# First-layer products for 111 graphs beside the Householder iterations, a split product with W1, and a transposed order in the second layer

## The edit

Three things. One: 111 graphs instead of 58 go beside the Householder iterations, one in each from the fifth on. In each such iteration TensorE does three of the four chunks of one graph's product with W1, then the next graph's transposes, and the fourth chunk after the three products of the Householder step; ScalarE does one graph's worth of all five operations. The other 17 graphs go into the six sweeps beside the pivots, and the 24 sweeps of the rounds hold none. The wait for the weights moves from before the first iteration to the fifth. Two: in the rounds a few counting steps sit some ticks later. Three: in the main loop an item of the second layer is transposed (h), multiplied by W1, copied (hw1) and then multiplied by U, and its transposed copy is made after the second of the four exponentials of the item two before it; the product with W2 moves behind the transposes of the probabilities and the product with UTI ahead of the key's; VectorE pools phi before g, and in first-layer items before its half of the normalisation.

```diff
-        BESIDE = N // 2 - 2
+        LATE = 4
+        BESIDE = N - 2 - LATE - 3
         AHEAD = 16 * (GRAPHS // SLOTS)
 
+        def beside_sweeps(k):
+
+            first = BESIDE + 3 * (k - ROUNDS * SWEEPS_ROUND)
+            return [g for g in range(first, first + 3) if BESIDE <= g < GRAPHS]
+
         def beside_sweep(k, g):
 
-            for place in range(3):
-                graph, i = BESIDE + 3 * k + place, g - (15 + 12 * place)
-                if graph < GRAPHS and 0 <= i < 12:
-                    return graph, i
-            return None, None
+            for place, graph in enumerate(beside_sweeps(k)):
+                if 0 <= g - (15 + 12 * place) < 13:
+                    yield graph, g - (15 + 12 * place)
...
-            def times_W1(g):
+            def times_W1(g, part):
 
                 pe.wait_ge(S["phTs"], g + 1)
-                for c in range(NC):
+                for c in part:
                     last = mm(b_f[0:N, bank(g):bank(g) + HID], aggT[:, g % 2, c * N:(c + 1) * N], w[0]["W1"][:, c, :],
                               start=(c == 0), stop=(c == NC - 1))
-                last.then_inc(S["phw"], 1)
-
-            pe.wait_ge(S["wloaded"], 16 * WLOADS)
+                if NC - 1 in part:
+                    last.then_inc(S["phw"], 1)
+
             for k in range(N - 2):
                 i = k % 2
 
                 pe.wait_ge(S["xcol"], k + 1)
                 mm(p_bc[0:N, 0:2], xh[:, i, 0:1].to_broadcast([N, N]), xh[:, i, :], start=True, stop=True).then_inc(S["norm2"], 1)
-                if k % 2 and k >= 3:
-                    turned_over(k // 2 - 1)
-                elif k % 2 == 0 and k >= 4:
-                    times_W1(k // 2 - 2)
+                j = k - LATE
+                if j == 0:
+                    pe.wait_ge(S["wloaded"], 16 * WLOADS)
+                if j >= 3:
+                    times_W1(j - 3, range(0, 3))
+                if 2 <= j < BESIDE + 2:
+                    turned_over(j - 2)
 
                 pe.wait_ge(S["vcol"], k + 1)
                 v = vcol[:, i:i + 1].to_broadcast([N, N])
                 mm(p_row[0:N, k:N], v, Amat[:, k:N], start=True, stop=True).then_inc(S["rowA"], 1)
                 mm(p_t[0:N, k:N], v, ident[0:N, k:N], start=True, stop=True).then_inc(S["rowV"], 1)
                 mm(p_o[0:N, 0:N], v, Qt, start=True, stop=True).then_inc(S["rowQ"], 1)
-
-            times_W1(BESIDE - 1)
+                if j >= 3:
+                    times_W1(j - 3, range(3, NC))
+
             pe.wait_ge(S["diagin"], 1)
             mm(p_bc[0:N, 0:3 * N], ones[0:N, 0:N], diag6[:, 0:3 * N], start=True, stop=True).then_inc(S["diagrow"], 1)
...
                 if g == 8 and k:
                     spread(k - 1)
-                graph, stage = beside_sweep(k, g)
-                if stage == 4:
-                    turned_over(graph)
-                if stage == 7:
-                    times_W1(graph)
+                for graph, stage in beside_sweep(k, g):
+                    if stage == 3:
+                        turned_over(graph)
+                    elif stage == 7:
+                        times_W1(graph, range(NC))
                 if r is None:
                     continue
...
                 if seg + 1 < SEGS and i in (7, 27):
                     less_diagonal(r, seg + 1, i // 20)
-                if seg and i == 13 + late:
+                if seg and i == (16 if seg < SEGS else 13 + late):
                     pe.wait_ge(S["agreed"], n)
                     counts(seg - 1, range(HALF, LEAF)).then_inc(S["counted"], 1)
                 if seg < SEGS and i == 22:
                     pe.wait_ge(S["signs_half"], n + 1)
                     pe.wait_ge(S["agreed"], n)
                     neighbours(seg, 0, HALF)
-                if seg < SEGS and i == 32:
+                if seg < SEGS and i == 33:
                     if seg == 0:
                         pe.wait_ge(S["cntread"], r + 1)
...
                     reached(pe, "h", base, second(X))
                     reached(pe, "phi", base, X - 2)
                     for c in range(NC):
-                        last = mm(b_a[:, c * N:(c + 1) * N], h[:, X % 2, c * 128:(c + 1) * 128], U[:, :],
-                                  start=True, stop=True)
+                        last = transpose(b_a[:, c * N:(c + 1) * N], h[:, X % 2, c * 128:(c + 1) * 128], ident[0:N, 0:N])
                     last.then_inc(S["agg"], 1)
                 if on(base, Y):
 
...
                     reached(pe, "aggT", base, second(X))
                     reached(pe, "key", base, X - 2)
                     for c in range(NC):
-                        last = mm(b_h[0:HID, 0:N], w[1]["W1"][:, c, :], aggT[:, X % 2, c * N:(c + 1) * N],
+                        last = mm(b_h[0:N, 256:256 + HID], aggT[:, X % 2, c * N:(c + 1) * N], w[1]["W1"][:, c, :],
                                   start=(c == 0), stop=(c == NC - 1))
-                    last.then_inc(S["h1p"], 1)
+                    last.then_inc(S["hw1p"], 1)
                 if first:
 
                     pe.wait_ge(s_hw[slot(X)], 16 * (X // 16) + 16)
...
                     mm(b_a[0:HID, :], w[layer(Y)]["pT"][:, :], x2[0:N + 1, Y % 4, :], start=True,
                        stop=True).then_inc(S["phip"], 1)
-                if on(base, X):
-
-                    reached(pe, "h1", base, X)
-                    mm(b_c[0:N, :], h1[:, X % 2, :], w[layer(X)]["W2"][:, :], start=True, stop=True).then_inc(S["x2p"], 1)
+                if last_layer:
+
+                    reached(pe, "hw1", base, second(X))
+                    mm(b_h[0:HID, 0:N], hw1[:, X % 2, :], U[:, :], start=True, stop=True).then_inc(S["h1p"], 1)
+                if on(base, Z):
+
+                    reached(pe, "x", base, Z - 1)
+                    mm(b_u[0:N, :], UTI[:, :], x2[0:N, Z % 4, :], start=True, stop=False)
                 if on(base, Y):
 
                     reached(pe, "phi", base, Y)
...
                             last = transpose(b_f[:, half * 512 + c * 128:half * 512 + (c + 1) * 128],
                                              prob[:, Z % 2, c, half * 128:(half + 1) * 128], ident[:, :])
                         last.then_inc(S["pt"], 1)
+                if on(base, X):
+
+                    reached(pe, "h1", base, X)
+                    mm(b_c[0:N, :], h1[:, X % 2, :], w[layer(X)]["W2"][:, :], start=True, stop=True).then_inc(S["x2p"], 1)
                 if on(base, Y):
 
                     reached(pe, "gp", base, Y)
...
                     last.then_inc(S["valp"], 1)
-                if on(base, Z):
-
-                    reached(pe, "x", base, Z - 1)
-                    mm(b_u[0:N, :], UTI[:, :], x2[0:N, Z % 4, :], start=True, stop=False)
-                if on(base, Y):
...
                 A(scr[:, 0:1], p_bc[0:N, 0:1], ACT.Sqrt, bias=scr[:, 15:16]).then_inc(S["norm"], 1)
-                g = k // 2
-                if k % 2:
-                    if g < BESIDE:
-                        mean(g)
-                    if g >= 1:
-                        turned(g - 1)
-                    if g < BESIDE:
-                        squares(g)
-                else:
-                    if g >= 1:
-                        centred(g - 1)
-                    if g >= 2:
-                        scaled(g - 2)
+                j = k - LATE
+                if j >= 4:
+                    scaled(j - 4)
+                if 2 <= j < BESIDE + 2:
+                    turned(j - 2)
+                if 0 <= j < BESIDE:
+                    mean(j)
+                if 1 <= j < BESIDE + 1:
+                    centred(j - 1)
+                if 0 <= j < BESIDE:
+                    squares(j)
             scaled(BESIDE - 1)
 
             def cosines(k):
...
-                elif stage == 1:
-                    squares(graph)
-                elif stage == 2:
-                    centred(graph)
-                elif stage == 5:
-                    turned(graph)
-                elif stage == 9:
-                    scaled(graph)
+                for graph, stage in beside_sweep(k, g):
+                    if stage == 0:
+                        mean(graph)
+                    elif stage == 1:
+                        squares(graph)
+                    elif stage == 2:
+                        centred(graph)
+                    elif stage == 6:
...
+                if seg and i == (11 if seg < SEGS else 9 + late):
                     act.wait_ge(S["agree"], 2 * n)
                     act.wait_ge(S["counted"], n - 1)
                     differ(seg - 1, HALF, LEAF).then_inc(S["agreed"], 1)
...
-                if seg < SEGS and i == 29:
+                if seg < SEGS and i == 31:
                     act.wait_ge(S["agree"], 2 * n + 1)
                     act.wait_ge(S["counted"], n)
...
 
+                def transposed():
+
+                    reached(act, "agg", base, second(X))
+                    reached(act, "hw1p", base, second(X) - 2)
```

(82 more changed lines are left out.)

## The computation

```python
def _ref(features, A, W1, b1, W2, b2, ...):          # one layer
    degv = A.sum(axis=0) + A.sum(axis=1) - jnp.diagonal(A)
    dinv = degv ** (-0.5)
    Ln = dinv[:, None] * (jnp.diag(degv) - A) * dinv[None, :]
    _, U = jnp.linalg.eigh(Ln)
    agg = jnp.einsum('vn,bvd->bnd', U, features)
    x = jax.nn.relu(agg @ W1 + b1) @ W2 + b2
    g_x = _maxpool2(_pw_conv(x, g_w, g_b)).transpose(0, 2, 1)
    theta_x = _pw_conv(x, th_w, th_b).transpose(0, 2, 1)
    phi_x = _maxpool2(_pw_conv(x, ph_w, ph_b))
    f = jax.nn.softmax(jnp.einsum('blc,bcm->blm', theta_x, phi_x), axis=-1)
    y = jnp.einsum('blm,bmc->blc', f, g_x).transpose(0, 2, 1)
    w_y = _pw_conv(y, wo_w, wo_b)
    z = batchnorm(w_y) + x
    return jnp.einsum('nv,bvd->bnd', U, z) + z

h = jnp.maximum(_layernorm(x), 0.0); x = x + _ref(h, adj, L0 weights)
h = jnp.maximum(_layernorm(x), 0.0); x = x + _ref(h, adj, L1 weights)
```

## Baseline

| what | value |
|---|---|
| median of three runs | 3911.8 us |
| the profiled execution, its span | 3902.69 us, 3900.9 us |
| busy share TensorE, VectorE, ScalarE, GpSimd | 88%, 64%, 39%, 22% |
| first product of the Householder iterations starts (after 10.36 us of idle TensorE, ended by the last load of the weights) | 25.69 us |
| TensorE busy, granted clock, 250 to 350 us (Householder) | 85.21 us of 100, 0.50 |
| starts of L373 and of L381 in two Householder iterations (timeline) | 302.13, 303.98; 305.92, 307.97; next L373 309.97 us |
| the same busy time and clock, 700 to 800 us (rounds) | 81.09 us of 100, 0.77 |
| the same, 1100 to 1150 us (pivots) | 1.25 us of 50, 0.50 |
| the same, 2000 to 2500 us (main loop) | 488.63 us of 500, 1.00 |
| ScalarE for one graph ahead: mean 0.62 + 0.19, squares 0.71 + 0.19, centred h 0.71, copy of the transposes 0.57, scaled copy 0.37 | us |
| starts of the transposes L564 in four items of the main loop running | 2501.44, 2511.01, 2522.14, 2533.28 us |

### Its profile

One profiled execution on the slowest core, in us unless ns is written; L12 is line 12 of the kernel. 1 busy time (PEld: TensorE's weight loads), 2 busy tenths in 40 slices (PEclk: granted clock), 3 DMA queues, 4 the chain that ended last, 5 costly groups with the idle time before them and its releaser, 6 DMA issues.

```text
span 3900.9 us, 54965 instructions
## 1 busy us (share of the span) xinstructions
PE 3425.3 (88%) x14702; PEld 2239.8 (57%) x14702; DVE 2491.8 (64%) x10221; ACT 1535.1 (39%) x4531; POOL 845.6 (22%) x2145
## 2 busy tenths in 40 slices
PE   5788868887703999999999999999999999999998
PEld 4677745555401666565666565665656665656665
DVE  6777788878897555555555555555555555555555
ACT  2444434444400434434444434444344444344433
POOL 0000024434330221112222122212121212121211
PEclk8555577778755999999999999999999999999999
DMA  3111111111100010111001111001110101100010
GB/s 84 39 39 42 39 33 42 40 41 43 38 1 1 21 27 20 31 33 29 27 20 29 29 35 27 20 27 32 29 32 20 27 26 33 34 20 27 22 30 16
DMA packets 93598, 117.34 MB, mean 30 GB/s; under 512 B 13887, under 2 KB 46723, under 8 KB 93299
## 3 DMA queue, kind: packets, MB, share of 16 engines
q1 hardware_dynamic: 93299, 113.89, 10.7%
HBM read 74.53 MB, written 39.32 MB: 29 GB/s over the span
## 4 chain that ended last, share of the span: by engine, by line
PE 54%; DVE 24%; ACT 12%; issue 7%; SPq 1%; DVEq 0%; POOL 0%; DMA 0%; ACTq 0%; POOLq 0%
PE ps_f L586 11%; ACT sb_prob L752 9%; DVE sb_nmax L1522 7%; PE ps_f L564 6%; PE ps_u L578 6%; PE ps_f L364 4%; PE ps_h L557 4%; PE ps_h L532 4%; PE ps_c L551 3%; PE ps_a L546 3%; PE ps_w L572 3%; DVE sb_phi L1505 2%; ACT sb_aggT L759 2%; PE ps_w L400 1%; PE ps_h L381 1%
## 5 line engine op out<-in xcount | busy, mean ns | idle before, releaser
L898 POOL TENSOR_TENSOR sb_prob<-sb_prob,sb_rinv 128x512 f32<-128x512 f32 x256 | 394.6, 1541 | 2121.7 <-DVE sb_rinv L1494 2121.7
L752 ACT ACTIVATE sb_prob<-ps_f,sb_nmax 128x256 f32<-128x256 f32 x1024 | 470.8, 472 | 799.3 <-DVE sb_nmax L1522 799.3
L1522 DVE TENSOR_REDUCE sb_nmax<-ps_f 128x4 f32<-128x1024 f32 x256 | 313.5, 1225 | 598.4 <-PE ps_f L586 598.4
L586 PE MATMUL ps_f<-sb_key,sb_x 121*128 121x256 f32 x2048 | 484.1, 379 | 0.0
L586 PEld LDWEIGHTS ps_f<-sb_key,sb_x 121*128 121x128 f32 x2048 | 387.0, 189 | 166.1 <-issue 97.1
L766 ACT ACTIVATE sb_key<-ps_h 121x256 f32<-121x256 f32 x256 | 98.1, 383 | 525.5 <-PE ps_h L557 525.5
L1517 DVE COPY sb_probT<-ps_f 128x512 f32<-128x512 f32 x256 | 177.1, 692 | 164.1 <-PE ps_f L564 164.1
L1529 DVE SCALAR_TENSOR_TENSOR sb_xs<-ps_u,sb_ushift,sb_xs 120x512 f32<-120x512 f32 x256 | 192.3, 751 | 138.3 <-PE ps_u L595 138.3
L551 PE MATMUL ps_c<-sb_W,sb_h 128*120 128x512 f32 x512 | 276.0, 620 | 2.1 <-ACT sb_h L762 2.1
L564 PE MATMUL ps_f<-sb_tab_ident,sb_prob 128*128 128x128 f32 x2048 | 265.7, 273 | 3.4 <-POOL sb_prob L898 3.4
L525 PE MATMUL ps_e<-sb_x,sb_gT 121*128 121x512 f32 x512 | 264.0, 597 | 0.8 <-DVE sb_x L1512 0.8
(11 more groups left out here) (476 smaller groups left out, 6405.8 us busy)
## 6 DMA issues: line engine op xcount, KB each, us to landing
sb_xs<-in_x_dram SPq DMA_DIRECT2D x256, 240.0 KB, 3.0
out_dram<-sb_xs SPq DMA_DIRECT2D x128, 240.0 KB, 2.5
hw_dram<-sb_hwo SPq DMA_DIRECT2D x128, 60.0 KB, 1.6
sb_hw<-hw_dram SPq DMA_DIRECT2D x128, 60.0 KB, 2.2
sb_W<-in_L_gnn_W_dram SPq DMA_DIRECT2D x4, 256.0 KB
sb_b<-in_L_gnn_b_dram SPq DMA_DIRECT2D x2, 240.0 KB
sb_tab_own<-tab_own_dram SPq DMA_DIRECT2D x1, 225.0 KB
sb_tab_notown<-tab_notown_dram SPq DMA_DIRECT2D x1, 225.0 KB
```

The source lines that it names most:

```text
L586: last = mm(b_f[:, c * NPOOL:(c + 1) * NPOOL], x2[0:N + 1, Y % 4, c * 128:(c + 1) * 128], key[:, Y % 2, :], start=True, stop=True)
L752: last = A(prob[:, Z % 2, c, :], b_f[:, c * NPOOL:(c + 1) * NPOOL], ACT.Exp, bias=nmax[:, Z % 2, c:c + 1], accum_out=rsum[:, Z % 2, c:c + 1])
L898: P.tensor_tensor(prob[:, Z % 2, :, 0:128], prob[:, Z % 2, :, 0:128], rinv[:, Z % 2, :].unsqueeze(2).to_broadcast([128, ROWCH, 128]), ALU. ...
L1522: reduce(nmax[:, Y % 2, :], b_f[:, :].rearrange("p (k m) -> p k m", m=NPOOL), AX.X, ALU.max, negate=True).then_inc(S["nmax"], 1)
```

## Forecast, written ahead of the run

It took a VectorE, TensorE and ScalarE chain to bound the Householder iterations, VectorE's count waits to slow the rounds, and TensorE, 98% busy, the main loop: 65 - 9 - 42 + 2 - 92 = -76 us, so 3836 us, between 3765 and 3915 us.

## Measured

New time over old: 0.9373, so faster.

The changed kernel takes 3665.85 us, the median of four runs (3664.65 to 3666.82), against 3912.16 us for the kernel before, four runs beside it: a ratio of 0.9373, 95% interval 0.9357 to 0.9389. In the profiled executions the span falls by 235.9 us.

| stage | before, us | after, us | difference | forecast |
|---|---|---|---|---|
| up to the first Householder product | 25.7 | 16.8 | -8.9 | -9 |
| Householder iterations | 465.9 | 452.3 | -13.6 | +65 |
| setting up the rounds | 21.7 | 21.7 | 0 | 0 |
| rounds | 549.1 | 496.0 | -53.1 | -42 |
| pivots, eigenvectors, weights | 185.0 | 185.0 | 0 | +2 |

A forecast was written before the change was run, and what follows sets the result against it.

The forecast's parts named there:

- the main loop gains 92 us: Main loop: transposes halve the first product, the copy comes earlier, reordering covers phi's wait; 0.36 us in 256 items, minus 92 us.
- The term for first-layer items: Main loop: a first-layer item takes 9.05 us instead of 9.42 us.
- The term for second-layer items: Main loop: a second-layer item takes 10.75 us instead of 11.13 us; first product 0.44 us less, product with U 0.22 us more.
- the Householder iterations lose 65 us: Householder iterations: a whole graph in each makes 4.5 us against a mean of 3.92 us, 0.58 us in 111 iterations.
- The 4.5 us: Householder iterations: time of one, taken between 5.3 us at the 0.50 clock and 4.0 us at full clock.
- ScalarE's time at the 0.50 clock: Householder iterations: transposes copied 3.0 us in, then 2.8 us before the root due 0.6 us into the next; 5.3 us each.
- The way to a slower kernel that was named: Clock stays 0.50 in Householder iterations, costing 153 us; half the main-loop gain; about 3970 us; slower given 0.11.
- the rounds gain 42 us: Rounds: without graphs most of VectorE's 41.9 us wait for counts goes; minus 42 us with smaller waits.
- smaller waits: Rounds: unnamed waits counted together with VectorE's wait for counts within the minus 42 us.
- 9 us from the later wait for the weights: Before the Householder iterations: starting before the weights have landed gives back about 9 us.
- 2 us lost beside the pivots: Pivots: they use ScalarE and TensorE hardly, so 17 graphs there cost about 2 us.

## Review

### Why the prediction was wrong

**The outcome and its main cause.** The kernel became 246 us faster by the medians. By the two traces, 160 us of the 236 us between the spans lie in the main loop, where TensorE now works without a gap: 500.00 us busy in 500 us, against 488.63 us. The gaps alone were about 60 us of the stage (an estimate: 11.37 us in each 500 us of 2653.5 us); the rest is time that counted as busy, in products that started late behind a wait and in eight instructions where four now do. An item of the second layer takes 10.24 us instead of 11.14 us, one of the first layer 9.10 us instead of 9.42 us (9.57 us in one of four). Of four edits to the main loop undone one at a time, the one that matters most is the early copy of the transposed h, made after the second of four exponentials: with that alone undone the kernel took 3783.7 us instead of 3665.9 us, and second-layer items 11.15 us, so that the other edits to them brought nothing without it. With TensorE's order undone (the product with W2 ahead of the key's again, the one with UTI behind woT's) the kernel took 94.6 us more, with VectorE's (phi pooled later again) 79.2 us, with h multiplied by U first again 55.7 us. Together with the 117.9 us of the copy that is more than twice the 160 us gained, so the gains do not add up: one wait left in place hides what the other edits bring.

**Forecast: the main loop gains 92 us, by taking waits out of it and halving the first product.** Right in direction and mechanism. (Its two terms, 0.38 and 0.37 us in 128 items each, make 96 us and not 92 us.) The term for first-layer items (9.42 to 9.05 us) nearly met the 9.10 us measured. The term for second-layer items was mis-sized: 11.13 to 10.75 us was forecast, a gain of 0.38 us, and 0.90 us came, in 128 items 67 us more. The step that failed is the size given to the waits. The forecast put 0.22 us of the 0.38 us down to TensorE's work (0.44 us less, 0.22 us more), which leaves 0.16 us for the earlier copy and the covered wait for phi; measured, those were 0.64 us. TensorE's waits in the trace of before, 2000 to 3500 us (total us, times, longest), show 0.27 us ahead of the product with W1 in a second-layer item, and 0.21 us ahead of the key's product in a first-layer one:

```profile
PE ps_h L532 <- ACT sb_aggT L759: 19.2, 72, 0.3
PE ps_h L557 <- DVE sb_phi L1505: 15.3, 74, 0.3
```

Behind a wait the product with W1 took 1.15 us, and without it takes 0.97 us; the key's product, whose weight load stood waiting for phi, falls in the same way from 0.62 to 0.43 us. TensorE's balance of a second-layer item: 0.27 us of plain wait, 0.18 and 0.19 us of those two starts, 0.48 us for transposes in place of products (0.89 to 0.41 us), less 0.21 us for the added product with U, together 0.91 us.

**Forecast: the Householder iterations lose 65 us, since ScalarE with a whole graph in each would set 4.5 us an iteration.** Wrong in sign, and the largest miss (79 us of the 160 us by which the fall of the span passed the forecast): they take 452.3 us instead of 465.9 us. The 4.5 us were a mixture of 5.3 us at the 0.50 clock and 4.0 us at full clock (the terms given for the first, 3.0 + 2.8 - 0.6 us, make 5.2 us). Measured are 4.30 us, 3.69 us, and a clock of 1.00 for most of the stage: from about 55 us, where the first product of an iteration falls from 0.56 to 0.37 us, to about 370 us. The step that failed is ScalarE's time at the 0.50 clock. From the copy of the transposes to the end of the squares it took 2.49 us, not 2.8 us, as the readings of the sums overlap with the next operations, and the root that follows begins 0.97 us into the next iteration instead of the 0.6 us assumed. So ScalarE did not set the time there: it waited 1.4 us in each iteration for the transposes, while TensorE, without a gap, needed the 4.30 us for its own work. At full clock ScalarE and the four transposes are the chain, as forecast, in 3.69 us. That a higher clock pays in this stage was shown with the kernel before: with unused products and transposes added on TensorE alone its Householder stage went from 465.9 to 420.6 us, and the granted clock rose from between 0.50 and 0.62 to 1.00. The way to a slower kernel that was named, a clock that stays at 0.50, held only in stretches near the end of that stage; even there an iteration costs 4.30 us.

**Forecast: the rounds gain 42 us.** Right, a little small: 53.1 us. VectorE's wait for counts fell by 30.5 us, from 41.9 to 11.4 us; its waits on ScalarE's roots (13.9 and 2.9 us), which the forecast counted among smaller waits within its 42 us, went as well. With the counting steps back at their earlier ticks the rounds kept their 496 us, so by elimination it is the absence of the graphs; no run put the graphs back.

**Forecast: 9 us from the later wait for the weights, 2 us lost beside the pivots.** 8.9 us came, and the stretch of pivots, eigenvectors and weights lost nothing (185.0 us in both).

**What stays open.** Why the clock falls after about 370 us in the changed kernel, and not in the kernel before with unused work added on TensorE, was not separated: the Householder products shrink alike in both.

### What to carry to other kernels

When an engine is busy 98% of the time, the last 2% do not bound what reordering can give: an instruction that starts after a wait can carry its start in its own busy time (here 0.18 and 0.19 us of two products), so compare its duration with that of the same product in a stretch without waits before summing. A copy that the busiest engine waits for belongs between the pieces of a long operation on the copying engine, not behind it (117.9 us here); and a new path for the data (here h1 by way of hw1) needs the order of the other products moved with it (94.6 us here). Where the granted clock is low in a stretch in which the engine has gaps, try useful work in the gaps: here it raised the clock for most of the stage, and the chain that the work was meant to hide behind became shorter. It is no rule, as the next section shows.

### What the runs showed of the hardware that was not expected

More work on TensorE shortened a latency chain: at 85.21 us of busy time in 100 us the clock stood at 0.50 in the kernel before, and with more products in the same stretch at 1.00 with 76.74 us busy, or 75.02 us with unused products added to the kernel before. The busy share misleads here, as records at half clock are longer: 0.56 us against 0.37 us for the first product of an iteration. The Trainium skill, page "TensorE: Matmul & The Clock Gate", section "What's actually happening", says that "the default state is throttled, and activity releases the throttle"; the direction agrees with these traces, from 0.50 to 1.00 with the added work. But a stretch of the changed kernel whose records fill it stayed at 0.50 (busy us of TensorE first, granted clock third from the end):

```profile
400.00:410.00 10.00, 10.00 (x48) 9.65 (x48) 6.77 (x47) 6.94 (x20) 1.48 (x4) 0.50 0.31 94
```

GpSimd's half of the normalisation took 1.54 us in every item before the change. In the changed kernel it takes 1.04 us in first-layer items, where VectorE pools phi from PSUM at that time instead of doing its own half of the normalisation, and still 1.54 us in second-layer items:

```profile
2514.13 1.04 POOL L916 TENSOR_TENSOR sb_prob<-sb_prob,sb_rinv 128x512 f32<-128x512 f32 x1 [8.21 <-DVE sb_rinv L1518]
2523.55 1.54 POOL L916 TENSOR_TENSOR sb_prob<-sb_prob,sb_rinv 128x512 f32<-128x512 f32 x1 [6.56 <-DVE sb_rinv L1518]
```

VectorE's own half, which begins 0.34 us before GpSimd's ends in the item of the first line, takes 0.88 us there and 0.69 us in that of the second. With VectorE's half put back ahead of phi GpSimd takes 1.54 us in first-layer items again. The Trainium skill, page "GPSIMD Engine Reference", section "1. Specifications", says that GpSimd's interfaces to SBUF are shared with VectorE and that VectorE's instructions with two SBUF inputs contend for them; VectorE's half of the normalisation has two such inputs, and the trace agrees: 1.54 us beside it, 1.04 us where the two overlap only at the end.
